# A two-block transformer layer on one core: loads and norms in another order, and half of the first batch's key tiles made beside the attention stream

**Trace summary.** The page is one execution under the profiler, slowest core; times in us unless marked ns, Lnnn a source line. Parts: engine busy times, 40 slices in busy tenths (PEclk is TensorE's granted clock), DMA queues, the critical chain, the costliest instruction groups (busy, mean ns, idle before and its releaser), DMA issues.

```text
span 884.4 us, 15963 instructions
## 1 busy us (share of the span) xinstructions
PE 813.3 (92%) x4516; PEld 517.4 (58%) x4516; DVE 709.5 (80%) x1523; ACT 699.2 (79%) x1165; POOL 34.8 (4%) x41
## 2 busy tenths in 40 slices
PE   3768999999989798979999999999999999999997
PEld 2522222222212396847777777777777777777775
DVE  6788842456787669838899999999999999899997
ACT  2769999899989754637788788888878778788786
POOL 1610000000000004000000000000000000000000
PEclk9969999999999999889999999999999999999999
DMA  4000000000000000076877777777777777777773
GB/s 121 1 1 1 1 1 2 1 1 1 1 1 1 1 2 13 31 181 163 201 193 193 202 195 189 200 196 191 198 192 197 189 191 203 183 195 198 195 194 98
DMA packets 66777, 99.89 MB, mean 113 GB/s; under 512 B 29270, under 2 KB 45942, under 8 KB 66742
## 3 DMA queue, kind: packets, MB, share of 16 engines
q1 hardware_dynamic: 66742, 99.44, 43.9%
HBM read 97.04 MB, written 2.36 MB: 112 GB/s over the span
## 4 chain that ended last, share of the span: by engine, by line
PE 49%; DVE 17%; DMA 13%; ACT 8%; issue 6%; SPq 5%; DVEq 2%; ACTq 0%
DMA wg_raw<-in_L_ffn_w_gate_dram 12%; PE PS L1468 6%; PE PS L1470 5%; PE PS L1469 5%; PE PS L1162 5%; PE PS L1475 5%; PE PS L1477 5%; PE PS L1476 5%; SPq L224 4%; ACT E L441 4%; DVE HM L1051 2%; PE PS L1148 2%; ACT SI L576 2%; PE PS L1211 2%; PE PS L1447 1%
## 5 line engine op out<-in xcount | busy, mean ns | idle before, releaser
L576 ACT ACTIVATE SI<-PS 128x512 f32<-128x512 f32 x320 | 191.9, 600 | 86.6 <-PE PS L1470 84.6
L1051 DVE TENSOR_TENSOR HM<-SI,CWB 128x512 f32<-128x512 f32 x320 | 221.4, 692 | 40.4 <-ACT SI L576 18.3
L441 ACT ACTIVATE E<-PS 128x1536 f32<-128x1536 f32 x171 | 233.7, 1498 | 9.1 <-PE PS L1148 8.8
L1056 DVE TENSOR_TENSOR HLo<-HM,HH 128x512 fp32r<-128x512 f32 x320 | 218.8, 684 | 0.1
L382 ACT ACTIVATE HH<-HM 128x512 fp32r<-128x512 f32 x320 | 199.2, 623 | 3.8 <-DVE HM L1051 3.8
L1162 PE MATMUL PS<-E,VS 128*32 128x512 f32 x1024 | 136.2, 612 | 3.6 <-DVE OS L756 2.6
L1468 PE MATMUL PS<-XH,wgH 128*128 128x512 f32 x320 | 134.4, 420 | 0.0
L1475 PE MATMUL PS<-HH,wdH 128*128 128x512 f32 x320 | 128.3, 401 | 0.9 <-DVE HLo L1056 0.9
L1469 PE MATMUL PS<-XL,wgH 128*128 128x512 f32 x320 | 126.9, 397 | 0.0
L1470 PE MATMUL PS<-XH,wgL 128*128 128x512 f32 x320 | 126.8, 396 | 0.0
L1477 PE MATMUL PS<-HH,wdL 128*128 128x512 f32 x320 | 126.8, 396 | 0.0
(11 more groups left out here) (221 smaller groups left out, 858.5 us busy)
## 6 DMA issues: line engine op xcount, KB each, us to landing
CWB<-combine_weights SPq DMA_DIRECT2D x320, 256.0 KB, 3.9
wg_raw<-in_L_ffn_w_gate_dram SPq DMA_DIRECT2D x80, 64.0 KB, 3.5
wd_raw<-in_L_ffn_w_down_dram SPq DMA_DIRECT2D x80, 64.0 KB, 3.7
X<-in_L_attn_x_dram SPq DMA_DIRECT2D x4, 256.0 KB, 3.7
combine_weights<-CWT SPq DMA_DIRECT2D x2, 512.0 KB, 2.9
out_dram<-X SPq DMA_DIRECT2D x4, 256.0 KB, 2.8
combine_weights<-CWT SPq DMA_DIRECT2D x2, 128.0 KB, 3.8
qkvw_raw<-in_L_attn_qkv_w_dram SPq DMA_DIRECT2D x1, 192.0 KB, 3.8
```

Source lines behind the costliest of these rows:

```text
L441: nc.scalar.activation(E[:, g % RING, 0:w, :], PS[:, 3 * (g % 2):3 * (g % 2) + w, :], ACT.Exp, scale=SCALE0).then_inc(S["exp_act"], 1)
L576: nc.scalar.activation(SI[:, slot % 2, :], bank(4 + slot % 2), ACT.Silu).then_inc(S["s_act"], 1)
L1051: TT(HM[:, slot % 4, :], SI[:, slot % 2, :], CWB[:, q, half, CH * c:CH * c + CH], ALU.mult)\
L1056: TT(HLo[:, slot % 4, :], HM[:, slot % 4, :], HH[:, slot % 4, :].bitcast(F32), ALU.subtract)\
```

**Starting point.**

- median of three runs: 882.32 us
- profiled execution: 886.64 us
- its span: 884.4 us (2.24 us less)
- granted TensorE clock, mean: 0.98
- busy: PE, DVE, ACT: 813.3, 709.5, 699.2 us
- 171 exponentials over 3 banks, L441: 233.7 us busy
- DVE, prologue and stream, 0 to 301.3 us: 202.1 us busy

**Reference program.**

```
xn  = layernorm(x)
h   = layernorm(xn) * ln_w + ln_b
qkv = h @ qkv_w.T + qkv_b            # (2, 1024, 3 * 16 * 8)
q, k = q / |q|, k / |k|              # per head, over 8 features
p   = softmax(q @ k.T * sqrt(8))     # 16 heads, 1024 x 1024, both batches
x1  = x + (xn + (p @ v) @ out_w.T + out_b) + fp4_ffn(xn)
```

**Patch.** Seven edits go together.

1. SyncE issues only the first two loads of X before the weights of queries, keys and values, the norm's weights and the bias; X's other half follows them, then out_w and out_b, which get a count of their own, `ld_out`. TensorE and ScalarE now wait for four loads (64).
2. VectorE computes the low half of the bias (`bl_dve`) after the norm of batch 0, not before it.
3. ScalarE and TensorE work on tiles 0 to 7 first (`heads(0)`, `heads(1)`), then transposes of the small weights, then `h_T(2)`, `h_T(3)` and tiles 8 to 15.
4. Sums and roots get a buffer per group, and group 1's QK one of its own (QKb), so VectorE can split group 0 right after its sum.
5. In the prologue only tiles 0 to 3 are split, laid out, transposed and copied; ScalarE takes tiles 0 and 2, VectorE 1 and 3.
6. Tiles 4 to 7 become four new items "h" of bank 7 at trios 1, 2, 5 and 7; scores of steps 4 to 7 wait for them.
7. The rest of `SHADE_AT` and VectorE's list below it are in another order. Apart from the h items they hold the same work; `residual()` stands after `output(14)` now and waits for `ld_out`.

The core of the diff (the table shows its first and last lines only):

```diff
-            for g in range(NG):
+            def load_x(g):
                 sp.dma_start(X[:, GT * g:GT * g + GT, :], x_t[:, GT * g:GT * g + GT, :]).then_inc(ld_x[g], 16)
+
+            load_x(0)
+            load_x(1)
             sp.dma_start(qkvw_raw[:, :, :], qkv_w.rearrange("(a p) h -> p a h", p=P)).then_inc(S["ld_attn"], 16)
-            sp.dma_start(outw_raw[:, :], out_w).then_inc(S["ld_attn"], 16)
...
+            load_x(2)
+            load_x(3)
+            sp.dma_start(outw_raw[:, :], out_w).then_inc(S["ld_out"], 16)
+            sp.dma_start(outb[:, :], out_b.partition_broadcast(P)).then_inc(S["ld_out"], 16)
...
-        SHADE_AT = {18: ("x", 0), 22: ("w", 2), 24: ("k", 0), 28: ("w", 0), 30: ("o", 0), 34: ("x", 1), 35: ("g", 0),
...
+        SHADE_AT = {1: ("h", 4), 2: ("h", 5), 5: ("h", 6), 7: ("h", 7), 18: ("x", 0), 23: ("w", 2), 26: ("o", 0),
...
@@ ScalarE @@
-            heads(0)
-            h_T(2)
-            heads(1)
-            h_T(3)
...
+            heads(0)
+            heads(1, range(0, 2))
             head_roots(0)
-            head_roots(1)
-            heads(2)
-            heads(3)
+            heads(1, range(2, GT))
             act.wait_ge(S["w2T_pe"], 1)
...
-            for t in by_act_tiles(0, NB):
+            h_T(2)
+            h_T(3)
+            heads(2)
+            head_roots(1)
+            heads(3)
+            head_roots(2)
+            for t in by_act_tiles(0, GT):
                 head_T(t)
-            for g in (2, 3):
-                head_roots(g)
+            head_roots(3)
...
@@ VectorE @@
             square_sums(0)
+            split_heads(0)
             square_sums(1)
-            for g in range(2):
-                split_heads(g)
-                head_rows(g)
+            for t in range(GT):
+                head_rows(t)
             square_sums(2)
-            for t in range(NB):
-                if t not in by_act_tiles(0, NB):
-                    head_T(t)
+            head_T(1)
             square_sums(3)
-
+            head_T(3)
+            def first_heads(t):
+                src = filled("h", t).bitcast(F16).rearrange("p (w n t) -> p w n t", w=2, n=NHG)
+                nc.vector.tensor_copy(KT[:, :, P * t:P * t + P], src[:, 1, :, :])
+                nc.vector.tensor_copy(QT[:, :, P * t:P * t + P], src[:, 0, :, :]).then_inc(S["shade_dve"], 1)
+
+            split_heads(1)
+            head_rows(4)
+            head_rows(5)
+            head_rows(6)
+            head_rows(7)
+            first_heads(4)
+            first_heads(5)
+            quantise_down()
+            first_heads(6)
+            first_heads(7)
+            quantise_x(0)
+            output(0)
             second_heads(2)
+            inputs_T(0)
             second_heads(3)
...
@@ TensorE @@
+                    if GT <= st < NB and h == 0:
+                        pe.wait_ge(S["shade_dve"], SHADE.index(("h", st)) + 1)
...
+            def first_heads_T(t):
+                o = bank_free("h", t).bitcast(F16)
+                pe.wait_ge(S["k4_dve"], t + 1)
...
-            for t in range(NB):
+            h_T(2)
+            h_T(3)
+            qkv(2)
+            qkv(3)
+            for t in range(GT):
                 heads_T(t)
```

More of the change, by code:

```diff
@@ L394, in h_T, with heads @@
                                      bias=cols[:, 1:2], scale=cols[:, 0:1]).then_inc(S["hT_act"], 1)
-            def heads(g):
-                for j in range(GT):
+            def heads(g, tiles=range(GT)):
+                for j in tiles:
                     t = GT * g + j
@@ L864, in _ @@
             output(5)
-            gate_out(3)
+            divide(4)
+            hidden(2)
+            quantise_hidden(1, 1)
+            gate_out(4)
+            hidden(3)
+            gate_out(5)
             second_keys(2)
-            gate_out(4)
-            divide(4)
+            output(6)
+            hidden(4)
+            hidden(5)
             divide(5)
-            hidden(3)
-            hidden(4)
-            output(6)
-            gate_out(5)
+            inputs_T(2)
+            gate_out(6)
@@ L874, in _ @@
             divide(6)
-            inputs_T(2)
-            hidden(5)
-            gate_out(6)
-            quantise_hidden(0, 1)
-            second_queries(2)
             gate_out(7)
```

180 lines of the change are left out of this document (92 added, 88 removed), and 17 rows, old and new, of the table SHADE_AT.

**Outcome.** New time over old: 0.989, so faster.

The changed kernel takes 875.62 us (median of ten runs) beside 884.61 for the kernel before (median of ten, the three runs of above among them): ratio 0.989 [0.987, 0.992], 9.0 us less. The forecast was -7.4. The profiled execution took 875.56 us, its span 873.4. Three positions cut it up: the first exponential, the copy rTr of ScalarE right behind the stream, and the first activation SI of the expert loop.

What follows compares the result with a forecast made beforehand. The stream was taken as bound by ScalarE, the prologue by a chain of waits between engines. -15.1 + 5.85 + 4.6 - 2.8 = -7.4 us, giving 874.9 us from the 882.32 median; range 869.0 to 880.5.

Steps and rivals of the forecast that it cites:

- Loads and first norm: Start of the prologue: fewer loads ahead and the bias after the norm let Hn start at 8.35 us, 5.1 earlier.
- the loads don't free the norm: Rival, prologue: four loads arrive as late as six or X's second half delays the norm; -2.3, 880.0 us; chance 0.06.
- Group 0 without group 1: Prologue: with only tiles 0 to 3 prepared, the first exponential starts at 39.3 instead of 54.40, 15.1 us earlier.
- The first nine trios: Start of the stream: group 1's split and layouts leave a TensorE hole and low clock, +5.85 us; exponential 9 near 58.4.
- The rest of the stream: After trio 9: VectorE's extra 12 us make copies late, +4.6; the old stall by the residual goes, -2.8.
- The place at 26: In the stream: the late copy output(1) makes exponential 26 start 0.9 us late.
- 60 and 124: In the stream: exponentials after trios 60, 103 and 124 are 0.8, 0.95 and 0.9 us late behind VectorE's late copies.
- -2.8 for the residual: Late in the stream: with residual() moved off output(13)'s neighbourhood, ScalarE's 2.79 us wait at 262.71 has no counterpart.
- A late copy costs a clock step too: Rival, stream: all four late places cost 2.8 us each, not about 1; -0.8, 881.5 us; chance 0.10.
- At the end nothing is gained and at most 1 us lost: Stream's end: VectorE's last roundings reach output(15) within 1 us of the last values, as before.
- The new list fits: Rival, stream: VectorE is nowhere late after trio 9, so 4.6 falls away; -12.0, 870.3 us; chance 0.20.
- slower: Rival, stream: VectorE behind throughout, each wait lowers the clock; six places costing 2.8 give +4.8, 887.1 us; chance 0.04.

Runs made afterwards that it cites:

- e1_loads: Kernel before with only the new load order and the bias after the norm: 879.9 us, ratio 0.996 to the kernel before.
- e2_no_h: Changed kernel without the h items, all eight key tiles made in the prologue: 883.2 us, ratio 0.999 to the kernel before.
- the two edits of the hole: On the changed kernel, separately: group 1's inverse root early, 875.4 us; 72 identity transposes while TensorE waits for tile 4, 875.8 us.
- e12_keys36: Changed kernel with second_keys(0) ahead of quantise_x(1) on VectorE and item x1 at trio 36: 876.8 us.
- e3_early_root: Changed kernel with group 1's inverse root moved into VectorE's idle time ahead of tile 1's copies: 875.4 us, ratio 0.989 to the kernel before.
- e10_again: Changed kernel run and profiled a second time, nothing edited: 876.0 us, ratio 0.990 to the kernel before.
- e11_both: Changed kernel with group 1's root early, 30 identity transposes in TensorE's hole and the residual in two: 868.72 us, ratio 0.982 to the kernel before.

**Why the prediction was right, and where not.**

- **Loads and first norm: right.** Hn 8.16 (forecast 8.35), tile 0 at 13.71 (14.05); e1_loads shows the part alone: 5.3 us at the first exponential, 6.2 at the loop. The rival that the loads don't free the norm is out.
- **Group 0 without group 1: right, 0.6 us short.** The four layouts ended at 30.64 as forecast (30.8), the last root at 37.4 instead of 38.0, the first exponential at 38.69 (39.3); -15.7 for -15.1. Other profiles had it at 37.5 to 38.7, a spread that I hadn't counted.
- **The first nine trios: right in mechanism, +5.3 for +5.85.** Exponential 2 waited 3.86 us (4 forecast), number 3 0.63 (1), TensorE's hole was 5.56 us (5.4), the clock was 0.50 and came back at 50 us, not 52. e2_no_h (exponential 9 at 61.70) and the two edits of the hole (6 earlier by 1.8 each, 3.9 together) measured the part by itself.
- **The rest of the stream: the sum nearly right in one profile, its cause wrong.** Forecast +4.6 - 2.8 = +1.8. From exponential 9 to the end of 170 it was 233.7 us before and 236.2 after, +2.5, but 232.9 in the second profile, -0.7. The place at 26 was right (1.32 for 0.9), but not for my reason: I put the late copies down to the 12 us of work that VectorE carries behind the stream's start, and e2_no_h, without that work, has the same stall at 26 and the same 232.9 us. VectorE had caught up at output(0), where it waited 0.28 us; in my walk quantise_x(0) and output(0) followed each other without a wait. Nothing stood at 60 and 124, and only 0.4 us at 101 and 0.3 at 104 for the 0.95 at 103. The small stalls, to be 1.05 us more, became fewer: 5.1 us in eleven places before, 4.0 in nine, these two among them. What I had not listed is 37, 0.6 us by the copy's lateness in the second profile, and 165. A copy 0.2 to 0.5 us off decides whether a place appears, and at a copy for which VectorE has to wait all lateness before it is forgotten; my walk over 200 us did not find these places. That the first profile comes near the forecast at the stream's end is luck: two clock steps (1.6 us each) took the place of the late copies that did not come.
- **-2.8 for the residual: half of it, and nothing for its new place.** The stall of 2.79 went. But 1.34 is what the late copy itself cost at the same place in e1_loads; the rest was a clock step. And the 4.6 us of the residual, for which I had no price behind output(14), are what makes output(15) late.
- **"A late copy costs a clock step too": sometimes, and without a late copy as well.** I priced it at all four places or none. The same instructions with the same waits cost 0.59 us in one profile and 2.20 in the next. At 165, and at 37 in e12_keys36, the clock fell with TensorE waiting for ScalarE only.
- **"At the end nothing is gained and at most 1 us lost": the step that missed most.** I looked at VectorE's roundings there and stopped at "within 1 us". With the residual between output(14) and output(15) VectorE needs 16.45 us where the values need 15.0, TensorE waits 1.4 us longer, and the wait can lower the clock in the feed-forward output. In the changed kernel's second profile this took 2.0 us up to the first hT, and the loop came 2.8 later behind rTr than in the first. The first profile had lost 1.6 us at 165 instead. Splitting the residual took the wait away. Against the first profile e3_early_root's gain went into this tail; against the second its 1.6 us were lost already in front of 37, to the clock step.
- **The new list fits, and slower:** on stalls the first didn't come in the first profile (9.15 us of them behind exponential 9, where 7.9 stood before), but nearly so in the second (5.9): there the stream ended 11.3 us earlier than before, near this rival's 12.0, and the tail took back 2.0. Six clock steps did not come.
- **The total.** -7.7 at the loop's start for -7.4, and -8.4 in the second profile. The other 3.3 us of the profiled pair are in the loop, whose scatter is of that size; over the medians, -9.0 [-11.7, -7.2], the forecast lies at the edge, and 874.9 for 875.62 owes some of its closeness to the base, which was 882.32 in the three runs shown and 884.61 beside the changed kernel.

**What to carry to other kernels.**

Work taken out of a serial prologue and put beside a stream is worth how much earlier the stream runs at full pace, not how much earlier it starts: 10.3 us of earlier start left 4.5 at exponential 9 and 2.8 to 3.5 at the loop. Before such a move, look at the engine that takes the work on. Give it what it can do in its idle time ahead of the move (the root, 1.75 us). Then find the next place where it waits for the stream: up to there it can catch up, as VectorE did at output(0). Behind that, go through its list from one such place to the next and compare the work between two copies with the time that the stream leaves for it. Where the work is longer (16.8 us from output(0) to output(1), 16.45 from output(14) to output(15), for some 15), the copy is late by the difference, whatever was won earlier; a large elementwise operation put into such a stretch is paid for there, and it is free where the engine idles. And one profile of a stall with a clock step in it is one draw: profile the same kernel twice before explaining it.

**What the runs showed of the hardware.**

TensorE's granted clock fell from 1.00 to 0.50 (2.4 to 1.2 GHz) in the middle of the stream though TensorE had not stood still for more than 1.3 us: behind waits of 0.87 and 0.39 us in one profile and not in the next of the same kernel (e10_again), behind one of 1.29 in e11_both, not behind one of 1.20 at 79.14 us in the changed kernel, and at 282 us of the changed kernel behind waits for ScalarE alone (0.95 and 0.36). Windows of the changed kernel and then of e10_again, at the same place:

```profile
91.00:92.00 1.00, 0.45 (x7) 0.10 (x3) 0.91 (x2) 1.00 (x2) 0.00 (x0) 1.00 0.00 0
92.00:93.00 1.00, 0.68 (x7) 0.51 (x7) 0.86 (x2) 1.00 (x2) 0.00 (x0) 1.00 0.00 0
93.00:94.00 1.00, 0.61 (x6) 0.31 (x5) 0.55 (x2) 1.00 (x2) 0.00 (x0) 1.00 0.06 16
94.00:95.00 1.00, 1.00 (x11) 0.41 (x13) 0.61 (x1) 1.00 (x2) 0.00 (x0) 0.69 0.00 0
95.00:96.00 1.00, 1.00 (x8) 0.20 (x4) 0.85 (x3) 1.00 (x2) 0.00 (x0) 0.50 0.00 0
```

```profile
91.00:92.00 1.00, 0.24 (x3) 0.00 (x0) 0.91 (x3) 1.00 (x2) 0.00 (x0) 1.00 0.00 0
92.00:93.00 1.00, 0.89 (x7) 0.52 (x7) 0.85 (x3) 1.00 (x2) 0.00 (x0) 1.00 0.00 0
93.00:94.00 1.00, 0.61 (x7) 0.42 (x4) 0.36 (x2) 1.00 (x2) 0.00 (x0) 1.00 0.00 0
94.00:95.00 1.00, 1.00 (x13) 0.38 (x15) 0.82 (x2) 1.00 (x2) 0.00 (x0) 1.00 0.00 0
95.00:96.00 1.00, 1.00 (x16) 0.13 (x4) 0.85 (x3) 1.00 (x1) 0.00 (x0) 1.00 0.00 0
```

TensorE worked as much (0.45 + 0.68 + 0.61 = 1.74 us of three, and 0.24 + 0.89 + 0.61 = 1.74), and the outcome differed. On sixteen value matmuls the step costs 3.39 - 1.92 = 1.5 us, and ScalarE waits 1.6 us longer for it (2.20 against 0.59).

The Trainium skill (TensorE: Matmul & The Clock Gate, Part 1: The HAM clock gate) says that the gate's watch is free-running and not reset when a kernel starts, so that the point at which a kernel comes to full clock varies from run to run. The two profiles fit this, though here it is the fall in mid-kernel that varies. The prediction took from the section that only long idleness lowers the clock; that does not hold here, by the waits above.
